# Routed experts with activations computed turned, and expert weights read from a ring of eight entries

**Profile.** One profiled execution on the slowest core, in us unless ns is written; L12 is line 12 of the kernel. 1 busy time (PEld: TensorE's weight loads), 2 busy tenths in 40 slices (PEclk: granted clock), 3 DMA queues, 4 the chain that ended last, 5 costly groups with the idle time before them and its releaser, 6 DMA issues.

```text
span 696.9 us, 22937 instructions
## 1 busy us (share of the span) xinstructions
PE 575.9 (83%) x5834; PEld 408.8 (59%) x5835; DVE 559.3 (80%) x1872; ACT 450.3 (65%) x1214; POOL 448.9 (64%) x643
## 2 busy tenths in 40 slices
PE   0789999999999999999983039999999999999400
PEld 0457777677777777777752016667666676666200
DVE  6579999999999999999982618878787887888342
ACT  1468888888888888888883016666666666666300
POOL 5533377878878787888877624555555555556465
PEclk9999999999999999999995559999999999999855
DMA  3221223313223232221110222222222222222299
GB/s 95 86 81 54 71 67 86 88 58 100 65 84 83 60 109 63 70 69 51 40 38 31 69 54 78 74 81 72 76 77 72 74 76 75 78 68 64 85 337 315
DMA packets 71904, 58.75 MB, mean 84 GB/s; under 512 B 13980, under 2 KB 63519, under 8 KB 71856
## 3 DMA queue, kind: packets, MB, share of 16 engines
q1 hardware_dynamic: 63152, 41.16, 21.2%
q0 software_dynamic: 8448, 16.93, 7.1%
q10 hardware_dynamic: 256, 0.07, 0.1%
HBM read 32.21 MB, written 22.23 MB: 78 GB/s over the span
## 4 chain that ended last, share of the span: by engine, by line
PE 57%; DVE 14%; issue 10%; POOL 7%; DMA 5%; SPq 4%; ACT 2%; DVEq 1%; ACTq 1%; POOLq 0%
PE ps L681 16%; PE ps L697 8%; PE ps L611 5%; PE ps L537 5%; PE ps L551 5%; PE ps L672 4%; POOL rows_by_expert L848 3%; DVE peak L1020 3%; DMA k_bd<-results_by_slot 3%; PE ps L595 3%; PE ps L664 2%; SPq L432 2%; PE ps L584 2%; DVE probs L1027 2%; PE ps L631 1%
## 5 line engine op out<-in xcount | busy, mean ns | idle before, releaser
L921 POOL DMA_INDIRECT results_by_slot<-yw,home_i x136 | 133.7, 983 | 115.5 <-issue 66.9
L848 POOL DMA_INDIRECT rows_by_expert<-routed,place_i x128 | 126.5, 988 | 37.0 <-issue 33.0
L681 PE MATMUL ps<-w,rows_t 128*128 x272 | 144.5, 613 | 0.0
L697 PEld LDWEIGHTS ps<-w_sb,act_t 128*128 128x128 f32 x544 | 81.8, 191 | 64.4 <-issue 61.9
L798 ACT ACTIVATE silu<-hid 128x256 f32<-128x256 f32 x136 | 56.6, 416 | 81.1 <-DVE hid L1181 76.1
L1181 DVE TENSOR_TENSOR hid<-ps,b 128x512 f32<-128x512 f32 x136 | 93.9, 691 | 7.4 <-PE ps L681 2.7
L733 ACT COPY probs_t<-ps 128x512 f32<-128x512 f32 x128 | 68.9, 589 | 31.0 <-PE ps L551 30.9
L551 PEld LDWEIGHTS ps<-ident,probs 128*128 128x128 f32 x512 | 54.7, 141 | 54.7 <-issue 35.5
L697 PE MATMUL ps<-w_sb,act_t 128*128 x544 | 82.9, 275 | 0.3 <-ACT act_t L790 0.3
L1020 DVE TENSOR_REDUCE peak<-ps 128x16 f32<-128x1024 f32 x64 | 77.5, 1212 | 3.4 <-PE ps L537 3.3
L1027 DVE TENSOR_TENSOR probs<-ps,peak 128x1024 f32<-128x1024 f32 x64 | 78.4, 1224 | 0.2
(11 more groups left out here) (139 smaller groups left out, 1214.9 us busy)
## 6 DMA issues: line engine op xcount, KB each, us to landing
rows<-rows_by_expert SPq DMA_DIRECT2D x136, 65.0 KB, 1.8
k_bd<-results_by_slot SPq DMA_DIRECT2D x16, 512.0 KB, 5.1
x_sb<-in_x SPq DMA_DIRECT2D x64, 64.0 KB, 2.4
ctx_in<-in_ctx SPq DMA_DIRECT2D x64, 64.0 KB, 2.1
k_bd<-k_rot SPq DMA_DIRECT2D x256, 16.0 KB
out<-x_sb SPq DMA_DIRECT2D x16, 256.0 KB, 4.4
results_by_slot<-yw,home_i POOLq DMA_INDIRECT x136
w<-in_w SPq DMA_DIRECT2D x8, 256.0 KB
```

Of the source, the lines that this page charges most:

```text
L681: nc.tensor.matmul(ps[:, r, :], rows_t[:, r, :], w01[:, bass.ds(hidden_at, 2 * H)], start=True, stop=True).then_inc(h_done, 1)
L697: last = nc.tensor.matmul(ps[:, 6 + r, 0:D], act_t[:, r, c, :], w2[:, bass.ds(result_at + c * D, D)], start=(c == 0), stop=(c == 1))
L848: nc.gpsimd.indirect_dma_start(out=rows_dram, out_offset=bass.IndirectOffsetOnAxis(ap=place_i[:, r, slot:slot + 1], axis=0), in_=routed[:, ...
L921: nc.gpsimd.indirect_dma_start(out=result_dram, out_offset=bass.IndirectOffsetOnAxis(ap=home_i[:, r, :], axis=0), in_=yw[:, r, :], in_offs ...
```

**Timings so far.**

| what | before |
|---|---|
| time, median of 3 (lowest to highest) | 699.09 us (698.08 to 699.85) |
| the profiled execution's own time, and its span | 698.65 us, 696.9 us |
| TensorE matmul busy | 575.9 us (83%) |
| VectorE busy | 559.3 us (80%) |
| ScalarE busy | 450.3 us (65%) |
| GpSimd busy | 448.9 us (64%) |
| data moved by DMA | 58.75 MB, mean 84 GB/s |

**Task.**

```python
logits = xt @ gate_w.T + gate_b
top_v, top_i = jax.lax.top_k(logits, TOP_K)
h0 = jnp.einsum('td,ehd->eth', xt, w0) + b0[:, None, :]
h1 = jnp.einsum('td,ehd->eth', xt, w1) + b1[:, None, :]
act = h0 * jax.nn.silu(h1)
out_all = jnp.einsum('eth,edh->etd', act, w2) + b2[:, None, :]
out_te = jnp.transpose(out_all, (1, 0, 2))
sel = jnp.take_along_axis(out_te, top_i[:, :, None], axis=1)
w = jax.nn.softmax(top_v, axis=-1)[:, :, None]
out = (w * sel).sum(axis=1)
```

**Change tried.** Each expert's weights and biases (900 words in each of 128 partitions, 461 KB) are first copied from the inputs into one DRAM table. In the expert stage SyncE loads, for each block, its expert's entry into one of eight SBUF entries, with a condition: the load is done only where the block's expert is another than that of the block eight before. The hidden product now has the weights as its stationary side, so the hidden layer comes out with its units on the partitions, and the two transposes of the activations and their copy go. The hidden bias becomes one value per partition, given to ScalarE's silu and to VectorE's product. Results come three steps after the rows, not four, and the laps are no longer taken in pairs. List words are read by SyncE alone. The hidden biases are turned once in the setup.

```diff
 def block_steps(engine, lap):
-    pair(0, 8)
-    with engine.Fori(1, BLOCKS // 16) as jj:
-        pair(2 * jj, 8)
-    pair(BLOCKS // 8 - 1, BLOCK_DRAIN)
+    lap(0, 8)
+    with engine.Fori(1, BLOCKS // 8) as ii:
+        lap(ii, 8)
+    lap(BLOCKS // 8, BLOCK_DRAIN)
...
+            nc.tensor.transpose(ps[:, 0, 0:4 * E], b01_rows[:], ident[0:4 * E, 0:4 * E]).then_inc(b_turned, 1)
...
+            nc.scalar.copy(b01_cols[:], ps[:, 0, 0:4 * E]).then_inc(b_cols_done, 1)
...
             def load_blocks(lap, again):
-                for quad in (0, 4):
-                    at = listed(mybir.EngineType.SP, blk_row_i, 8 * lap + quad, 4, E * REGION)
-                    for k in range(quad, quad + 4):
-                        if again:
-                            sp.wait_ge(weight_done, 8 * lap + k - 7)
-                        sp.dma_start(rows[:, k, :], rows_dram[bass.ds(at[k - quad], P), :]).then_inc(r_in[k], 16)
+                code = listed(mybir.EngineType.SP, blk_row_i, 8 * lap, 8, 16 * E * REGION + 15,
+                              "the list is made from counts of rows on the chip, 128 to a block, clamped to the last expert")
+                for k in range(8):
+                    if again:
+                        sp.wait_ge(weight_done, 8 * lap + k - 7)
+                    sp.dma_start(rows[:, k, :], rows_dram[bass.ds(code[k] // 16, P), :]).then_inc(r_in[k], 16)
+                    if again:
+                        sp.wait_ge(yb_done, 8 * lap + k - 7)
+                    sp.dma_start(wall[:, k, :], wall_dram[bass.ds(code[k] // 2 % 8 * P, P), :],
+                                 cond=code[k] % 2).then_inc(wall_in[k], 16)
...
-                    for c in range(2):
-                        last = nc.tensor.transpose(ps[:, 4 + r, c * P:(c + 1) * P],
-                                                   act_sb[:, r, c * P:(c + 1) * P], ident[:])
-                    last.then_inc(at_done, 1)
...
-                    nc.tensor.matmul(ps[:, r, :], rows_t[:, r, :], w01[:, bass.ds(hidden_at, 2 * H)],
-                                     start=True, stop=True).then_inc(h_done, 1)
...
+                    pe.wait_ge(wall_in[q], 16 * (ii + (k - HIDDEN) // 8) + 16)
+                    if block_runs(ii, k, HIDDEN + 2):
+                        pe.wait_ge(act_done, j - 1)
+                    for w, done in ((1, h1_done), (0, h0_done)):
+                        for c in range(2):
+                            last = nc.tensor.matmul(ps[:, 2 * r + w, c * P:(c + 1) * P],
+                                                    wall[:, q, w * H + c * P:w * H + (c + 1) * P],
+                                                    rows_t[:, r, :], start=True, stop=True)
+                        last.then_inc(done, 1)
...
-                    nc.scalar.activation(silu[:, r, :], hid[:, r, H:2 * H], ACT.Silu).then_inc(silu_done, 1)
+                    for c in range(2):
+                        nc.scalar.activation(silu[:, r, c, :], ps[:, 2 * r + 1, c * P:(c + 1) * P], ACT.Silu,
+                                             bias=wall[:, (k - HIDDEN) % 8, WALL - 2 + c:WALL - 1 + c] if c == 0 else
+                                             wall[:, (k - HIDDEN) % 8, WALL - 1:WALL]).then_inc(silu_done, 1)
...
+                    for c in range(2):
+                        last = nc.vector.scalar_tensor_tensor(
+                            act_t[:, r, c, :], ps[:, 2 * r, c * P:(c + 1) * P], wall[:, (k - GLU) % 8, WALL - 4 + c:WALL - 3 + c],
+                            silu[:, r, c, :], ALU.add, ALU.mult)
+                    last.then_inc(act_done, 1)
...
-                    nc.vector.tensor_tensor(hid[:, r, :], ps[:, r, :], b01[:, bass.ds(hidden_at, 2 * H)],
-                                            ALU.add).then_inc(hb_done, 1)
```

More of the change, by code:

```diff
@@ L48 @@
 FILL = 2 * LAP + FIRST
-ROWS_T, META, HIDDEN, GLU, ACT_T, RESULT = 0, 1, 1, 2, 3, 4
-BLOCK_DRAIN = 4
+ROWS_T, META, HIDDEN, GLU, RESULT = 0, 1, 1, 2, 3
+BLOCK_DRAIN = 3
+WALL = 2 * H + 2 * D + D + 4
 def tile(ii, k, lag):
@@ L86, in block_steps @@
 def block_steps(engine, lap):
-    def pair(ii, count):
-        words = lap(ii, 8, ahead=True)
-        lap(ii + 1, count, words)
-    pair(0, 8)
-    with engine.Fori(1, BLOCKS // 16) as jj:
-        pair(2 * jj, 8)
-    pair(BLOCKS // 8 - 1, BLOCK_DRAIN)
+    lap(0, 8)
+    with engine.Fori(1, BLOCKS // 8) as ii:
+        lap(ii, 8)
+    lap(BLOCKS // 8, BLOCK_DRAIN)
 def block(ii, k, lag):
@@ L105, in block_runs @@
     return not isinstance(ii, int) or 0 <= 8 * ii + k - lag < BLOCKS
-assert BLOCKS // 8 % 2 == 1
 def flamingo_block(nc, a, out):
@@ L120, in flamingo_block @@
         rows_dram = nc.dram_tensor("rows_by_expert", [E * REGION + P, ROW], F32, kind="Internal").ap()
+        wall_dram = nc.dram_tensor("weights_by_expert", [E * P, WALL], F32, kind="Internal").ap()
         result_dram = nc.dram_tensor("results_by_slot", [2 * TOKENS, D], F32, kind="Internal").ap()
@@ L154, in flamingo_block @@
         tgate = sb("tgate", [P, 2])
[L155 to L158, removed]
+        wall = sb("wall", [P, 8, WALL])
+        b01_rows = sb("b01_rows", [4 * E, P])
+        b01_cols = sb("b01_cols", [P, 4 * E])
         x = sb("x_sb", [P, T, D])
@@ L220, in flamingo_block @@
         blk_em = sb("blk_em", [P, BLOCKS])
[L221 to L224, removed]
         blk_row_i = sb("blk_row_i", [P, BLOCKS], I32)
+        blk_new = sb("blk_new", [P, BLOCKS])
+        blk_code = sb("blk_code", [P, BLOCKS])
         rows = sb("rows", [P, 8, ROW])
         rows_t = sb("rows_t", [P, 2, P])
-        hid = sb("hid", [P, 2, 2 * H])
-        silu = sb("silu", [P, 2, H])
-        act_sb = sb("act_sb", [P, 2, H])
+        silu = sb("silu", [P, 2, 2, P])
         act_t = sb("act_t", [P, 2, 2, P])
@@ L329, in flamingo_block @@
         rt_ready = sem("rows_t_ready")
-        h_done = sem("hidden_done")
-        hb_done = sem("hidden_biased")
+        wall_in = [sem(f"expert_in{i}") for i in range(8)]
+        b_turned = sem("bias_columns_turned")
+        b_cols_done = sem("bias_columns_copied")
+        h1_done = sem("hidden1_done")
+        h0_done = sem("hidden0_done")
         silu_done = sem("silu_done")
-        act_done = sem("act_done")
-        at_done = sem("act_turned")
-        at_ready = sem("act_t_ready")
+        act_done = sem("act_t_ready")
         y_done = sem("y_done")
@@ L345, in flamingo_block @@
         stored = [sem(f"stored{i}") for i in range(4)]
-        W_LOADS = 2
+        W_LOADS = 3
         program = ctx.enter_context(nc.Block())
@@ L369, in all_counted, with listed @@
             return values
-        def listed(engine, table, first, count, most):
+        def listed(engine, table, first, count, most, safe=None):
             return list(nc.values_load_multi_w_load_instructions(
[L374 to L392, removed]
+                table[0:1, bass.ds(first, count)], engines=(engine,), min_val=0, max_val=most,
+                skip_runtime_bounds_check_because=safe)[1])
         @program.sync
@@ L402, in load_expert @@
                 if part == 0:
-                    sp.dma_start(w01[:, bass.ts(e, 2 * H)], a["w01"][:, bass.ts(e, 2 * H)]).then_inc(w_in2, 16)
+                    sp.dma_start(wall_dram[bass.ts(e, P), 0:2 * H], a["w01"][:, bass.ts(e, 2 * H)]).then_inc(w_in2, 16)
                 elif part == 1:
-                    sp.dma_start(w2[:, bass.ts(e, 2 * D)], a["w2"][:, bass.ts(e, 2 * D)]).then_inc(w_in2, 16)
+                    sp.dma_start(wall_dram[bass.ts(e, P), 2 * H:2 * H + 2 * D], a["w2"][:, bass.ts(e, 2 * D)]).then_inc(w_in2, 16)
                 elif part == 2:
-                    sp.dma_start(b01[:, bass.ts(e, 2 * H)], wide(a["b01"][bass.ts(e, 2 * H)], P)).then_inc(w_in2, 16)
-                elif part == 3:
-                    sp.dma_start(b2[:, bass.ts(e, D)], wide(a["b2"][bass.ts(e, D)], P)).then_inc(w_in2, 16)
+                    sp.dma_start(wall_dram[bass.ts(e, P), 2 * H + 2 * D:2 * H + 3 * D],
+                                 wide(a["b2"][bass.ts(e, D)], P)).then_inc(w_in2, 16)
+            sp.dma_start(b01_rows[:], a["b01"].rearrange("(r p) -> r p", p=P)).then_inc(w_in, 16)
             def load_x(ii, k):
@@ L443, in _ @@
                 place_keys(0, k)
-            for part in range(4):
+            for part in range(3):
                 load_expert(0, part)
@@ L461, in _ @@
             sp.dma_start(rows_dram[E * REGION:E * REGION + P, :], pad_rows[:]).then_inc(pads, 16)
+            sp.wait_ge(b_cols_done, 1)
+            sp.dma_start(wall_dram.rearrange("(e p) c -> p e c", p=P)[:, :, 2 * H + 3 * D:WALL],
+                         b01_cols[:].rearrange("p (e c) -> p e c", c=4)).then_inc(w_in2, 16)
             sp.wait_ge(pad_ready, 1)
@@ L465, in _ @@
                     sp.dma_start(rows_dram[bass.ds(at, P), :], pad_rows[:]).then_inc(pads, 16)
-            sp.wait_ge(list_ready, 2)
+            sp.wait_ge(list_ready, 1)
+            sp.wait_ge(w_in2, 48 * E + 16)
             for q in scat:
```

(104 more changed lines are left out.)

**After the run.** The kernel now needs 4.2% less time.

| what | after |
|---|---|
| time, median of 4 (lowest to highest) | 669.88 us (668.47 to 671.04) |
| the kernel before beside it, median of 4 | 699.47 us |
| ratio, with its 95% interval | 0.9577 (0.9551 to 0.9603), 29.6 us less |
| the profiled execution's span | 668.4 us, before 696.9 us |

What follows compares the result with a forecast made beforehand. TensorE was taken to bound the expert stage: 136 x 1.48 + 17 x 0.4 = 208 us against 241, 33 us saved. With 9 us charged for loads and setup, 699 - 33 + 9 = 675 us, range 658 to 698.

Steps and rivals of the forecast that it cites:

- its own period goes to 1.43 us: Expert stage, TensorE: 0.11 transpose + 0.44 result + 0.88 hidden = 1.43 us a block, against 1.63 us before.
- the hidden product keeps its cost: Expert stage, TensorE: eight passes of 128 columns at 0.11 us are 0.88 us, against 0.86 us for 512 columns before.
- the addition that VectorE loses and the copy that ScalarE loses: Expert stage: VectorE loses its 512-wide addition and ScalarE the copy of the activations; no separate size given.
- the stalls of some 1.4 us where a pair turns: Expert stage, end of a pair of laps: some 1.4 us, put down to reading list words on TensorE and VectorE.
- The 0.4 us where a lap turns: Expert stage after the change: 0.4 us charged at each of 17 lap turns, on top of 136 blocks.
- 1.48 for 1.45 us: Expert stage after the change: the forecast took 1.48 us a block, over TensorE's need of 1.43 us.
- GpSimd lies close behind: Expert stage: GpSimd's scatter goes at 0.95 + 0.30 = 1.25 us when nothing holds it, with some register work added.
- The 5 us for the reloads: Expert stage: 64 loads of 461 KB, issued about four blocks ahead, which absorbs most; 5 us charged.
- The way to a loss, 712 us: Expert stage: slow loads sharing queues, all 64 exposed at 2.4 us a block, TensorE's clock falling; slower had chance 0.14.
- the 3 us for the first weights: Start of the expert stage: loading the first weights was charged 3 us.
- the 1 us in the setup: Setup: the bias columns were charged 1 us.
- the 241 us taken for the stage before: Expert stage before the change, from about 411 to 652 us; against 208 us forecast after, 33 us saved.

**Why the prediction held, and where its terms were off.**

The prediction was 675 us in a range of 658 to 698, with a chance of 0.82 of faster; measured were 669.9 us against 699.5.

The main cause of the gain is TensorE's shorter period, 1.45 us a block and not 1.63, which over 135 intervals is 24 us: the two transposes of the activations are gone (0.22 us), and VectorE's 512-wide addition, which by the trace would have held the period at 1.51 us, is gone too. Second comes that TensorE and VectorE no longer read words of the block list into registers to find the expert (13.8 us). Between the first and the last result scatter the stage went from 232.9 to 202.1 us, which is 30.8 us, more than the 28.5 us by which the whole span fell. The reloads of weights take 7.9 us back. Adding two transposes per block to the changed kernel brought the period from 1.45 to 1.67 us and the time to 691.3 us, so TensorE sets the pace there. Taking the list words alone out of the kernel before, with the address arithmetic on them, gave 685.5 us, 13.8 less.

Step by step:

- That TensorE bounds the stage and its own period goes to 1.43 us was right: 1.45 us measured. So was that the hidden product keeps its cost as eight passes of 0.11 us: 0.89 us.
- The prediction named the addition that VectorE loses and the copy that ScalarE loses, but took TensorE's sum as the pace without following a period of these two engines; here the reasoning had a gap. With the transposes alone left out of the kernel before, the time was 685.7 us and the period 1.51 us, not 1.41: a loop of VectorE's 512-wide addition (0.68 us), silu (0.42) and product (0.42, the next addition starting after 0.34) closes in 1.5 us by the trace, though no run took it apart. That the time still came out near 675 us is in part luck: the change takes that addition away too, which the prediction names but does not use. With words and transposes both left out, the kernel before took 673.2 us at 1.51 us a block; the changed kernel without reloads takes 662.0 at 1.45. Of these 11.2 us the period explains 8 (135 x 0.06), and two intervals of 1.6 us at each turn of a lap, which the former still has, most of the rest.
- That the stalls of some 1.4 us where a pair turns are the reading of the list words was right: with them left out of the kernel before it took 685.5 us, and nearly all intervals became an even 1.63 us without them.
- The 0.4 us where a lap turns, 7 us in all, was mis-sized. It is 0.08 us and given back in the next interval, so nothing. Together with 1.48 for 1.45 us, the stage was put some 11 us too long (136 x 0.03 + 6.8).
- That GpSimd lies close behind, at 1.25 us a scatter, was about right. Where it lags it scatters at intervals of 1.28 to 1.29 us, 0.16 us under TensorE's 1.45, and the added two transposes show that it is not what sets the pace.
- The 5 us for the reloads, issued about four blocks ahead, were mis-sized: 7.9 us, since the kernel without reloads took 662.0 us. With reloads of an eighth of the size it took 665.0, so their bytes cost about 5 us. For the other 3 us the trace of that run points at SyncE, which issues a pair of loads each 1.51 us against TensorE's 1.45; no run isolates it. The lead was about right (rows are issued 3.8 to 6.6 us ahead of their transposes after the first lap, 2.6 to 4.5 periods); what ran late were the row loads, which I had not thought of as the victims. The Trainium skill, page "DMA: Bandwidth & Descriptors", section "Queues, rings and completion order", says that each DMA engine takes the descriptors of a ring in order. This trace agrees as far as it can show it: a row load of 65 KB issued after a reload took 5.6 us, against a median of 1.8 us before.
- The way to a loss, 712 us, did not come. It wanted loads well below the 332 GB/s of the end stage, each exposed at 2.4 us a block, and a falling clock. While entries are reloaded (434 to 438 us) the DMA engines moved 356 GB/s, TensorE waited for rows at five blocks after the start, 0.3 to 0.8 us each, and the granted clock stayed at 1.00 from 430 to 626 us. Nor does 712 us follow from its own terms: 64 blocks at 2.4 and not 1.48 us are 59 us, so 699 - 33 + 59 + 4 = 729 us; 712 comes out only against the 1.74 us of the kernel before.
- Neither the 3 us for the first weights nor the 1 us in the setup is seen. From first row load to first result scatter it is 12.56 us against 12.32, and the first attention transpose starts at 16.07 us against 16.14.

The kernels laid in a row give the sizes: 699.5 us, less 13.8 for the words, less 12.3 for the transposes (685.5 to 673.2), less 11.2 for all that still differs from the changed kernel without reloads, the VectorE and ScalarE loop and the turns above all (673.2 to 662.0), plus 7.9 for the reloads (662.0 to 669.9). That these end at the measured time is so by construction, as each is a difference of two measured kernels, and proves nothing by itself.

The forecast was a gain of 24 us and 29.6 came. By intervals of the traces, words, period and turns save 37.7 us between the first and the last result scatter (232.9 to 195.2 without reloads) where 33 were forecast. The sum came out nearer than its terms, by luck: the stage after was put some 11 us too long, but the 241 us taken for the stage before held some 8 us of filling and draining and the 208 us set against it none. The reloads take 6.9 us back in the two profiled executions (202.1 less 195.2) where 5 were charged (1.1 us of it at one place, where VectorE waited for a late scatter and TensorE for VectorE), the way from the first row load to the first result scatter 0.2 us where 3 were charged, and the stretches outside 2.2 us (2.6 - 0.7 + 0.3), which gives the 28.4 us between the spans.

The attention stage, which computes the same, ended 2.6 us later in the profiled execution of the changed kernel. I don't count this to the change: over the eight traces the last scatter of rows starts at 406.0 to 407.7 us in kernels built on the one before and at 406.9 to 408.8 us in those built on the changed one. The two ranges overlap, so whether the copies of the weights to DRAM slow that stage by a microsecond stays open.

**What to carry to other kernels.**

Before work is taken off the busiest engine, follow the next engine's program order through one period: a hand-over from one engine to another and back (here addition, silu, product) can close in less time than the bottleneck and more than what is hoped for, while its busy share looks harmless. Values read into registers on an engine that sets the pace belong on one that doesn't: leaving them out was worth 13.8 us here, as much as leaving out the two transposes (13.6 us). Large conditional loads on a queue are paid for by the small loads behind them: here 65 KB took 5.6 us to arrive. To issue the small ones further ahead is the remedy that suggests itself; no run tried it. Look at the issuing engine's own pace too: a pair of loads each 1.51 us is slower than the 1.45 us of the engine that it feeds.

**What the runs showed of the hardware beyond what was expected.**

- The same product as eight passes of 128 columns with eight weight loads costs TensorE hardly more than as two passes of 512 with two: 0.89 us against 0.86 us, at the full granted clock. TensorE's weight loads are then as full as the matmuls, 8.00 of 8.00 us in the quiet window.
- In all eight traces the 114th result scatter comes 4.0 to 4.6 us after the one before, whatever the kernel, and GpSimd then catches up at 1.29 us a scatter. In seven of them it costs nothing or nearly so, as TensorE goes on, its periods there at most 0.2 us longer. In the trace of the changed kernel VectorE waits for an earlier result scatter to land, 0.41 us at first and then 1.81 us, TensorE waits 0.84 us for VectorE's product, and one period is 2.55 us, 1.1 us lost. That this is the reloads' doing is likely, as it is absent without them, but not shown. What makes the 114th scatter late stays open.

```profile
594.13 0.15 DVE L1127 CAST home_i<-rows 128x1 int32<-128x1 f32 x1 [0.41 <-DMA results_by_slot<-yw,home_i]
...
596.59 0.98 POOL L885 DMA_INDIRECT results_by_slot<-yw,home_i  x1 [3.03 <-ACT yw L766]
...
601.40 0.15 DVE L1127 CAST home_i<-rows 128x1 int32<-128x1 f32 x1 [1.81 <-DMA results_by_slot<-yw,home_i]
...
602.30 0.71 PE L653 MATMUL ps<-wall,act_t 128*128 128x128 f32 x4 [0.84 <-DVE act_t L1137]
```

- In the changed kernel a conditional load whose condition is false keeps SyncE for 0.08 us where a true one has 0.33 us, and the pairs come each 1.26 us and not 1.51:

```profile
443.11 0.08 SPq L460 DMA_DIRECT2D wall<-weights_by_expert  x1
443.50 0.33 SPq L457 DMA_DIRECT2D rows<-rows_by_expert  x1
444.36 0.08 SPq L460 DMA_DIRECT2D wall<-weights_by_expert  x1
444.76 0.33 SPq L457 DMA_DIRECT2D rows<-rows_by_expert  x1
```
